# Attention on one Trainium2 core: the maxima's rows written by VectorE instead of a transfer, query tiles of adjacent queries, and loads moved to SyncE

**Profile.** How to read it: one execution, slowest core, us unless ns; L and a number is a source line. 1 busy time by engine, 2 the same in 40 slices (tenths; PEclk the granted TensorE clock), 3 DMA queues, 4 the chain that set the end, 5 groups by cost and what they waited for, 6 DMA issues and landing times. The chain is left out here.

```text
span 3118.4 us, 49774 instructions
## 1 busy us (share of the span) xinstructions
PE 2769.1 (89%) x12728; PEld 1965.3 (63%) x12728; DVE 1887.3 (61%) x4122; ACT 1980.3 (64%) x3417; POOL 1440.4 (46%) x1403
## 2 busy tenths in 40 slices
PE   5898988989889898898888989884899999999999
PEld 4555555555555555565555655642688888888887
DVE  3665656566566666665656556552765666666664
ACT  3776766667667676676766767662655656656554
POOL 2566666666666666666566666664111010010110
PEclk7999999999999999999999999986999999999999
DMA  4333333333333333333333333321323323323321
GB/s 144 109 114 115 122 110 120 113 116 125 106 119 116 123 119 106 123 113 131 111 109 118 112 112 126 103 93 61 135 95 128 107 89 134 108 81 135 108 91 72
DMA packets 163705, 348.74 MB, mean 112 GB/s; under 512 B 25984, under 2 KB 28032, under 8 KB 163392
## 3 DMA queue, kind: packets, MB, share of 16 engines
q1 hardware_dynamic: 142544, 279.09, 26.3%
q0 software_dynamic: 20976, 67.92, 6.9%
HBM read 245.21 MB, written 100.66 MB: 111 GB/s over the span
## 5 line engine op out<-in xcount | busy, mean ns | idle before, releaser
L771 DVE CUSTOM_DVE_ANT_0 a_unused<-a_psS,a_maskb 128x512 bf16<-128x512 f32 x1024 | 665.3, 687 | 427.1 <-PE a_psS L481 374.5
L653 ACT ACTIVATE a_pT<-a_psX 128x512 f32<-128x512 f32 x1024 | 556.4, 597 | 381.1 <-PE a_psX L491 373.1
L659 ACT ACTIVATE a_psX<-a_maskT 128x512 f32<-128x512 uint8 x1024 | 576.5, 608 | 0.0
L481 PE MATMUL a_psS<-a_k_stack,a_q_stack 96*128 96x512 f32 x1024 | 404.1, 474 | 182.7 <-DMA a_k_stack<-a_stacks 162.3
L414 POOL TENSOR_TENSOR a_psumP<-a_pT 128x512 f32<-128x512 f32 x256 | 329.4, 1287 | 360.0 <-PE a_lin L529 336.3
L481 PEld LDWEIGHTS a_psS<-a_k_stack,a_q_stack 96*128 96x128 f32 x1024 | 284.9, 316 | 306.5 <-issue 213.9
L491 PE MATMUL a_psX<-a_q_stack,a_k_stack 98*128 98x512 f32 x1024 | 360.8, 425 | 13.5 <-ACT a_psX L659 9.8
L417 POOL TENSOR_TENSOR a_psumP<-a_psumP,a_pT 128x512 f32<-128x512 f32 x256 | 329.3, 1286 | 24.8 <-ACT a_pT L653 13.1
L419 POOL TENSOR_TENSOR a_psumP<-a_psumP,a_pT 128x512 f32<-128x512 f32 x256 | 328.0, 1281 | 20.1
L1037 POOL TENSOR_TENSOR f_vare<-f_mv,f_eps_c 128x4 f32<-128x4 f32 x16 | 9.0, 564 | 616.5 <-DVE f_mv L1242 616.5
L519 PE MATMUL a_psC<-a_pT,a_v 128*32 128x512 f32 x2048 | 260.3, 628 | 3.5 <-ACT a_maskT L689 3.5
(11 more groups left out here) (166 smaller groups left out, 5424.0 us busy)
## 6 DMA issues: line engine op xcount, KB each, us to landing
a_stacks<-a_stage SPq DMA_DIRECT2D x128, 512.0 KB, 5.3
f_raw<-in_L_ffn_W SPq DMA_DIRECT2D x128, 512.0 KB, 5.7
a_q_stack<-a_stacks SPq DMA_DIRECT2D x256, 128.0 KB
a_k_stack<-a_stacks SPq DMA_DIRECT2D x256, 128.0 KB
a_tile<-in_x POOLq DMA_DIRECT2D x80, 256.0 KB, 5.6
a_tile<-in_ctx POOLq DMA_DIRECT2D x64, 256.0 KB, 6.0
a_q_stack<-a_stacks SPq DMA_DIRECT2D x256, 64.0 KB
a_k_stack<-a_stacks SPq DMA_DIRECT2D x256, 64.0 KB
```

Source lines behind the costliest of these rows:

```text
L481: nc.tensor.matmul(psS[:, qt % 2], queries[:, qt], k_stack[:MROW, j], start=True, stop=True).then_inc(s_full, 1)
L653: nc.scalar.activation(pT[:, j, kt], psX[:, kt % 2], ACT.Exp).then_inc(exp_done, 1)
L659: nc.scalar.activation(psX[:, kt % 2], maskT[:, kt], ACT.Copy, scale=MASKED).then_inc(seeded, 1)
L771: nc.vector.tensor_tensor_reduce(unused[:, qt % 2], psS[:, qt % 2], maskb[:, qt], -1.0, 3e38, ALU.add, ALU.min, nmax[:, qt:qt + 1]).then_i ...
```

**Timings so far.**

| | us |
|---|---|
| median of 3 runs | 3114.55 (3108.03 to 3118.29) |
| profiled execution, its time | 3119.95 |
| profiled execution, span | 3118.4 |

**Reference program.**

```python
# x, ctx: (16, 512, 512) f32; mask: (16, 1, 512, 512) bool, True = masked; H = 16 heads of HD = 32
def attention(queries, ctx, mask):
    q = split_heads(queries @ Wq + bq); k = split_heads(ctx @ Wk + bk); v = split_heads(ctx @ Wv + bv)
    scores = einsum('bhqd,bhkd->bhqk', q, k) / sqrt(HD)
    scores = where(mask, -1e15, scores)
    attn = softmax(scores, axis=-1)
    return merge_heads(einsum('bhqk,bhkd->bhqd', attn, v)) @ Wo + bo

x = x + tanh(g_xattn[0]) * attention(layernorm(x), ctx_1024, mask)
x = x + tanh(g_ffn[0]) * ffn(layernorm(x))   # a second phase of the kernel, not touched
```

**Modification.**

- The maxima rows become 32 rows of `q_stack` (96 to 127: 16 copies of the upper part, 16 of the lower), written by four VectorE copies per head from the transposed block; the matching rows of `k_stack` hold 2/32 = 1/16. The two transfers per head from `nm_rows` are gone, and the turned product has 128 rows of contraction instead of 98.
- A tile of queries is 128 adjacent ones instead of every fourth one; the mask is loaded and turned to match.
- SyncE issues the first x tile, all context tiles and the first store of a batch, which GpSimd did; the weights' loads at the start come in another order.
- A few pieces of work move by one slot.

```diff
--- before.py
+++ after.py
@@ -53,7 +53,7 @@
     NG = H // G
     SCALE = float(HD) ** -0.5
     MROW = BLK * HD
-    KS = MROW + 2
+    KS = P
     assert T == 512 and D == 512 and G == 4 and TT == 4 and DT == 4
 
     with ExitStack() as st:
@@ -86,6 +86,7 @@
         both = sb("stage", [P, 2, T], F32R)
         stage = both[:, 0], both[:, 1]
 
+
         q_stack, k_stack = sb("q_stack", [KS, G, T], F32R), sb("k_stack", [KS, G, T], F32R)
         v = sb("v", [P, TT, D])
         maskb = sb("maskb", [P, TT, T], BF16)
@@ -93,7 +94,7 @@
         unused = sb("unused", [P, 2, T], BF16)
         nmax = sb("nmax", [P, TT])
         nm_cols = sb("nm_cols", [P, TT, 2], F32R)
-        nm_rows = sb("nm_rows", [P, TT * HD], F32R)
+        nm_rows = sb("nm_rows", [P, TT * HD])
         pT = sb("pT", [P, G, TT, T])
         psumP = sb("psumP", [P, G, T])
         ones = sb("ones", [P, HD])
@@ -125,7 +126,7 @@
         stacked = [sem(f"stacked{j}") for j in range(G)]
         s_full, max_done = sem("s_full"), sem("max_done")
         nm_hi, nm_lo, nm_turned = sem("nm_hi"), sem("nm_lo"), sem("nm_turned")
-        nm_in = [sem(f"nm_in{j}") for j in range(G)]
+        nm_in = sem("nm_in")
         staged, bo_full = sem("staged"), sem("bo_full")
         primed, seeded, st_full, exp_done = sem("primed"), sem("seeded"), sem("st_full"), sem("exp_done")
         psumP_done = sem("psumP_done")
@@ -189,8 +190,8 @@
             16: [("xt", 1, C), ("wo", 1, A, 0, 6)], 17: [("wo", 1, A, 6, 10), ("xt", 2, B)],
             18: [("wo", 1, A, 10, ALL), ("xt", 3, C)], 19: [("wo", 2, B, 0, 5), ("ct", 1, C)],
             20: [("wo", 2, B, 5, 7), ("ct", 2, A)], 21: [("wo", 2, B, 7, 9), ("xt", 0, C)],
-            22: [("ct", 3, A), ("wo", 2, B, 9, ALL), ("q", 0, C, 0, 2)], 23: [("q", 0, C, 2, 8)],
-            24: [("sums", 1, B), ("ct", 0, A), ("q", 0, C, 8, ALL)], 25: [("wo", 3, B, 0, 9)],
+            22: [("ct", 3, A), ("wo", 2, B, 9, ALL)], 23: [("q", 0, C, 0, 7)],
+            24: [("sums", 1, B), ("ct", 0, A), ("q", 0, C, 7, ALL)], 25: [("wo", 3, B, 0, 9)],
             26: [("wo", 3, B, 9, ALL), ("k", 0, C, 0, 7)], 27: [("k", 0, C, 7, ALL)], 28: [("q", 1, B, 0, 5)],
             29: [("q", 1, B, 5, ALL), ("k", 1, A, 0, 2)], 30: [("k", 1, A, 2, 7)],
             31: [("k", 1, A, 7, ALL), ("sums", 2, B), ("v", 0, C, 0, 4)],
@@ -200,7 +201,7 @@
             0: [("k", 1, A)], 3: [("halve", 2)], 4: [("v", 0, C), ("v", 1, A)],
             6: [("v", 2, B)], 7: [("q", 2, C)], 9: [("v", 3, B), ("halve", 3)], 10: [("k", 2, A)],
             13: [("q", 3, C)], 14: [("norm", 1)], 15: [("norm", 2)], 16: [("k", 3, B), ("norm", 3)], 17: [("xt", 1, C)],
-            18: [("xt", 2, B)], 19: [("xt", 3, C)], 20: [("ct", 1, C)], 21: [("ct", 2, A), ("norm", 0)], 22: [("xt", 0, C)],
+            18: [("xt", 2, B)], 19: [("xt", 3, C)], 20: [("ct", 1, C), ("norm", 0)], 21: [("ct", 2, A)], 22: [("xt", 0, C)],
             23: [("ct", 3, A)], 25: [("ct", 0, A), ("q", 0, C)], 28: [("k", 0, C), ("halve", 0)], 29: [("halve", 1)],
             30: [("q", 1, B)], 31: [("mask", 0)],
         }
@@ -209,17 +210,18 @@
         ON_DVE = {
             0: [("scale", 2), ("k", 1, A)], 7: [("invert", 3, A), ("q", 2, C)], 8: [("scale", 3), ("stats", 1)],
             10: [("k", 2, A), ("stats", 2)], 12: [("stats", 3)], 13: [("q", 3, C)], 15: [("invert", 0, C), ("wo", 0, A)],
-            16: [("k", 3, B)], 17: [("scale", 0), ("xt", 1, C)], 18: [("xt", 2, B)],
-            19: [("xt", 3, C), ("wo", 1, A), ("stats", 0)], 20: [("ct", 1, C)], 21: [("ct", 2, A)], 22: [("xt", 0, C)],
+            16: [("k", 3, B)], 17: [("scale", 0), ("xt", 1, C)], 18: [("xt", 2, B), ("stats", 0)],
+            19: [("xt", 3, C), ("wo", 1, A)], 20: [("ct", 1, C)], 21: [("ct", 2, A)], 22: [("xt", 0, C)],
             23: [("ct", 3, A), ("wo", 2, B)], 24: [("invert", 1, B)], 25: [("ct", 0, A), ("q", 0, C), ("scale", 1)],
             27: [("wo", 3, B)], 28: [("k", 0, C)], 30: [("q", 1, B)], 31: [("invert", 2, B)],
         }
 
+        ON_SP = {7: [("store", 0), ("x", 0), ("ctx", 1)], 8: [("ctx", 2), ("ctx", 3)], 10: [("ctx", 0)]}
+
         ON_POOL = {
             1: [("res", 0)], 2: [("res", 1), ("x", 1)], 3: [("x", 2)], 4: [("x", 3), ("lower", 2)], 5: [("bias", 0)],
-            6: [("bias", 1)], 10: [("lower", 3)], 13: [("rstd", 1, TT)], 16: [("store", 0)], 17: [("x", 0), ("ctx", 1)],
-            18: [("ctx", 2)], 19: [("ctx", 3)], 20: [("store", 1), ("rstd", 0, 1)], 21: [("res", 2)],
-            22: [("bias", 2), ("ctx", 0)], 24: [("store", 2)], 25: [("res", 3)], 26: [("bias", 3)], 28: [("store", 3)],
+            6: [("bias", 1)], 10: [("lower", 3)], 13: [("rstd", 1, TT)], 19: [("rstd", 0, 1)], 20: [("store", 1)], 21: [("res", 2)],
+            22: [("bias", 2)], 24: [("store", 2)], 25: [("res", 3)], 26: [("bias", 3)], 28: [("store", 3)],
             29: [("lower", 0)], 30: [("lower", 1)],
         }
         ADDED = {
@@ -270,14 +272,13 @@
 
         @block.sync
         def _(sp):
-            for k, w in enumerate((Wq, Wk, Wv, Wo)):
-                if k == 1:
-                    sp.wait_ge(x_loaded[TT - 3], 16)
-                if k == 2:
-                    sp.wait_ge(ctx_loaded[TT - 1], 16)
-                sp.dma_start(pT[:, k], w.rearrange("(t p) n -> p t n", p=P)).then_inc(w_in[k], 16)
-                if k == 2:
-                    sp.dma_start(mask8[:], mask[0, 0].rearrange("(p t) k -> p t k", t=TT)).then_inc(mask_loaded, 16)
+            def load_weights(k):
+                sp.dma_start(pT[:, k], (Wq, Wk, Wv, Wo)[k].rearrange("(t p) n -> p t n", p=P)).then_inc(w_in[k], 16)
+
+            sp.dma_start(tile[:, 0], x[0, :P]).then_inc(x_loaded[0], 16)
+            load_weights(0)
+            sp.wait_ge(x_loaded[TT - 3], 16)
+            load_weights(1)
 
             def take_to_dram(n, kind, g):
 
@@ -300,18 +301,24 @@
                 sp.dma_start(q_stack[2 * HD:MROW, j].bitcast(F32), q[1]).then_inc(stacked[j], 16)
                 sp.dma_start(k_stack[2 * HD:MROW, j].bitcast(F32), k[0]).then_inc(stacked[j], 16)
 
-            def maxima_rows(n, h):
-
-                j = h % G
-                wait_apart(sp, nm_turned, n_head(n, h))
-                for half in range(2):
-                    to = q_stack[MROW + half:MROW + half + 1, j].bitcast(F32).rearrange("p (b q) -> p b q", b=G)
-                    sp.dma_start(to, nm_rows[half * (HD // 2)::HD].bitcast(F32)).then_inc(nm_in[j], 16)
+            def store(n, t):
+                wait_apart(sp, wo_evac, n_tok(n, t))
+                sp.dma_start(x1[n, t * P:(t + 1) * P], to_add[t]).then_inc(x1_stored[t], 16)
+
+            def load_x(n, t, prev):
+                if prev:
+                    wait_apart(sp, x1_stored[t], 16 * (n - 1))
+                else:
+                    wait_apart(sp, ct_full, n_turn(n - 1, t))
+                sp.dma_start(tile[:, t], x[n, t * P:(t + 1) * P]).then_inc(x_loaded[t], 16)
+
+            def load_ctx(n, t):
+                wait_apart(sp, xt_full, n_turn(n, t))
+                sp.dma_start(tile[:, t], ctx_in[n, t * P:(t + 1) * P]).then_inc(ctx_loaded[t], 16)
 
             def load_mask(n):
-
                 wait_apart(sp, maskb_done, 2 * n)
-                sp.dma_start(mask8[:], mask[n, 0].rearrange("(p t) k -> p t k", t=TT)).then_inc(mask_loaded, 16)
+                sp.dma_start(mask8[:], mask[n, 0].rearrange("(t p) k -> p t k", p=P)).then_inc(mask_loaded, 16)
 
             def body(i, prev, cur, nxt):
                 for h in range(H):
@@ -320,8 +327,6 @@
                             stack_head(i, h + 2)
                     elif nxt:
                         stack_head(i + 1, h + 2 - H)
-                    if cur:
-                        maxima_rows(i, h)
                     if h in STAGED:
                         kind, g = STAGED[h]
                         if h > 8:
@@ -331,6 +336,20 @@
                             take_to_dram(i, kind, g)
                     if h == 3 and cur and nxt:
                         load_mask(i + 1)
+                    for kind, t in ON_SP.get(h, ()):
+                        n = batch_of(kind, 2 * h, i, prev, cur, nxt)
+                        if n is None:
+                            continue
+                        if kind == "store":
+                            store(n, t)
+                        elif kind == "ctx":
+                            load_ctx(n, t)
+                        elif cur:
+                            load_x(n, t, prev)
+                    if h == 10 and nxt and not cur:
+                        load_weights(2)
+                        sp.dma_start(mask8[:], mask[0, 0].rearrange("(t p) k -> p t k", p=P)).then_inc(mask_loaded, 16)
+                        load_weights(3)
 
             iterations(sp, body)
             for t in range(TT):
@@ -346,7 +365,7 @@
             nc.gpsimd.memset(zero_c, 0.0).then_inc(pool_consts, 1)
             nc.gpsimd.memset(ones[:], 1.0).then_inc(pool_consts, 1)
```

(36 more changed lines are left out.)

**Estimate beforehand.** The prediction took TensorE to set the pace in the attention phase, so its gaps count; 55 + 45 + 3 - 25 - 10 = 68 us off gave 3,046 us, 8 in 10 between 2,985 and 3,110.

**After the run.** New time over old: 1.0632, so slower.

| | median, us | ratio to before, 95% interval |
|---|---|---|
| before | 3114.88 (3108.03 to 3118.29) | |
| after | 3310.64 (3309.56 to 3312.83) | 1.0632 [1.0613, 1.0651] |

The kernel became 196 us slower. The feed-forward phase takes about 961 us in both profiles; the attention phase grew.

A forecast was written before the change was run, and what follows sets the result against it.

The forecast's parts named there:

- the price of a copy: VectorE, attention phase: four small copies per head at 0.25 to 0.5 us each, 1 to 2 us per head.
- mostly absorbed: VectorE, busy 4.9 of 8.0 us per head, takes in most of the copies' time; 25 us lost through later maxima and evacuations.
- The other side that the prediction named: Copies held about 1.1 us each, VectorE over 9 us per head and setting the pace: about 3,250 us; slower 0.15.
- TensorE's two gains: Attention phase: 55 us off from contiguous weight loads and 45 us off from stacks landing earlier.
- The weights' load: Score matmul's load from 316 to 199 ns, 120 us if never hidden; a little under half taken, 55 us off.
- The stacks' transfers: Two of six transfers per head go, stacks land earlier: a quarter to a third of 162 us waits, 45 us off.
- SyncE's loads: Context, first x tile and a store move into the queue that carries the stacks: 10 us back.
- The 3 us at the start: Start of the kernel: a gain of perhaps 3 us.

**Why the prediction was wrong.**

The forecast was 68 us faster; the kernel became 196 us slower, 3310.6 us.

**The main cause.** VectorE's four 32x128 float32 copies per head, from one place in on-chip memory to another, are held while a GpSimd addition is under way. A copy took 224 ns at the median and 646 ns in the mean; four of them beside a chain of 1.26 to 1.30 us additions took 4.81 us, where four with GpSimd idle took 0.98 us. Over the trace 447 of the 1,024 copies took over 300 ns, and every one of them ended 80 to 97 ns behind the end of a GpSimd addition. With only the operation exchanged, for a maximum over an axis of one element that took 278 to 285 ns each, the kernel took 3123.6 us instead of 3310.6: 187 of the 196 us. With the copies kept and GpSimd's additions shortened to 321 ns, the copies took 258 ns in the mean and the kernel 3090.9 us.

The Trainium skill, page "SBUF — State Buffer", section "Who interferes with whom", states the rule: copy and cast on VectorE can use a second port pair that it shares with GpSimd, and whoever comes second is blocked until the other's instruction ends, while an instruction with at most one input there and outside those modes does not contend. This case's trace agrees on both sides: held copies took up to 1842 ns where free ones took about 220, and the one-input maximum never took over 285 ns beside the same additions.

**How it reached the end.** The copies stand in front of the next head's maxima, in order, on VectorE. The score matmuls have two result buffers and can't run ahead of the maxima, so TensorE waited 278.9 us for them (19.4 before) and its weight loads 440.2 us (40.2 before). VectorE was not full: over 560 us in the middle it was busy 474 us, and TensorE 465. So the delay was passed on by the order of the work, copies ahead of maxima ahead of matmuls. TensorE also ran at a lower mean granted clock, 0.928 over the span against 0.951 with the exchanged operation, and the same matmuls were busy 2827.7 us against 2750.0. That the longer gaps brought the clock down is likely but not shown.

**The step that failed: the price of a copy.** The prediction took 0.25 to 0.5 us a copy, mostly absorbed, and 25 us in all. The copies took 0.646 us in the mean, 2.6 us per head instead of 1 to 2, and their being held alone cost 187 us. The price came from the mean of a 128x4 subtraction beside them, 480 ns, with one case at 1.69 us. The spread of that subtraction in the kernel before tells more (minimum, median and maximum in ns):

```profile
L777 DVE TENSOR_TENSOR a_nm_cols<-a_nmax,a_nm_cols x256: 146/202/3265, 63.4 to 2105.9; 128x4 fp32r<-128x4 f32 x128
```

Its mean was a mix: 109 of the 256 took over 300 ns, and each of those ended 17 to 34 ns behind the end of a GpSimd instruction. The copies were held about as often, 447 of 1,024, but stand four in a row, and each can be held anew by the next addition of a chain. "Mostly absorbed" failed with the price: held copies kept VectorE busy for 356 us more than the exchanged operation, and 187 us of it reached the end.

**The other side that the prediction named.** It was that every copy is held for about 1.1 us, VectorE becomes full and sets the pace, and the kernel takes about 3,250 us, with a chance of 0.15 for slower. The hold was the right mechanism, with too low a chance. The way to the end was not: the mean copy took 0.646 us and VectorE was busy 474 of 560 us. Nor does its sum come out: 1.1 to 1.3 us more for each of 256 heads is 282 to 333 us, and less the 100 us taken for TensorE's two gains that gives about 3,300 to 3,350 us. That the measured 3310.6 us lies in there is luck.

**Transfers against copies that aren't held: a gain forecast, a loss measured.** The prediction took 45 us off for the two transfers per head that go and 25 us back for the copies, 20 us off together. With the exchanged operation the kernel takes 25 us more than with the transfers put back (3123.6 against 3098.3 us). Even without the hold the two terms together missed by 45 us, and no run separates them. Part of the 25 us may be that this operation takes 55 ns longer than a free copy. Work that is not held was in fact mostly absorbed: VectorE's busy time was 291 us longer (2155.2 against 1864.0), and 25 us of that reached the end.

**The weights' load: right mechanism, too large.** Contiguous columns cut the score matmul's weight load from 316 to 199 ns, 120 us over 1,024 loads. The prediction took 55 us of it; with that line alone changed the kernel took 3094.0 us against 3114.1, 20 us off. The weight loads overlap the matmul in front, and the size of the gain showed in TensorE's busy time, which fell by 23.4 us.

**The stacks' transfers: no gain that the runs show.** The 45 us were to come from a shorter wait of the score matmuls for the keys' stack. With the exchanged operation that wait is 170.4 us, against 162.3 before. With the transfers put back and the rest of the change kept it is 221.0 us. That looks like a gain of 50 us from dropping the transfers, but a wait is put down to what came last, and the matmuls' wait for the maxima rose from 24.0 to 90.2 us between these two kernels. Together the two waits are 245.0 us with the transfers and 260.6 without. Whether the stacks landed earlier therefore stays open; time was not gained.

**SyncE's loads and the start.** The prediction charged 10 us for SyncE's loads. The kernel with adjacent queries, SyncE's loads and the moved pieces, but with transfers in place of copies, took 3098.3 us, and the one with only the adjacent columns 3094.0, a difference inside the spread of their runs. The 3 us at the start were not gained: the first score matmul starts 59.2 us into the changed kernel and 58.8 into the one before.

So the measured steps from before to after are: 20 us off for the weights' load, 4 us back for SyncE's loads and the rest (no clear effect), 25 us for four more operations less the transfers, and 187 us for their being held. They add up to the 196 us because each is the difference of two neighbouring runs; the prediction had 55 off, 7 back, and 20 off for the last two together.

**What to carry to other kernels.**

Before small VectorE copies go beside a busy GpSimd, look up in the trace how wide the spread of such an operation is, not its mean: minimum, median and maximum tell whether it is held. Here a maximum over an axis of one, an operation of one input that GpSimd did not hold, was 55 ns slower than the copy at the median and 367 ns faster in the mean, and exchanging it was worth 187 us. Don't count the time that weight loads lose as time gained: here 120 us of shorter loads gave 20 us, about what the matmuls' own busy time lost.

**What the runs showed of the hardware that was not expected.**

- A chain of GpSimd additions let one waiting VectorE copy through between two additions and then held the next one: four copies ended behind four additions, 4.81 us instead of 0.98. In 71 of 256 heads each of the four copies took over 300 ns.
- A copy that began while GpSimd was issuing a transfer was held through the addition behind it too: 31 copies took 1.5 to 1.84 us.
- GpSimd's additions did not become longer beside the copies: 1280, 1283 and 1276 ns in the mean, against 1287, 1286 and 1281 before.
- A float32 copy of 32x128 took 219 ns at best, and the maximum over an axis of one on the same elements 278 ns, so the copy is 59 ns faster an operation when nothing holds it.
- A VectorE transpose of 128x128 elements took 410 ns when its output was laid out with a step of four elements, and 312 ns in the mean with adjacent ones, in the changed kernel as in the one with the transfers put back, where no copies stand behind it.
